# Slots one to three of the second stage get an order of their own on every engine

**Profile.** The page is one execution under the profiler, slowest core; times in us unless marked ns, Lnnn a source line. Parts: engine busy times, 40 slices in busy tenths (PEclk is TensorE's granted clock), DMA queues, the critical chain, the costliest instruction groups (busy, mean ns, idle before and its releaser), DMA issues.

```text
span 724.2 us, 12667 instructions
## 1 busy us (share of the span) xinstructions
PE 707.7 (98%) x3684; PEld 572.1 (79%) x3684; DVE 572.6 (79%) x1171; ACT 377.2 (52%) x1094; POOL 372.9 (51%) x429
## 2 busy tenths in 40 slices
PE   8899999997999999999999999999999999999998
PEld 5455556576888888888888888888888888888876
DVE  4888887665888887888778788877877888778985
ACT  5567754445554645564564456454645554445531
POOL 1568776746435634463464356434734563237533
PEclk9999999999999999999999999999999999999999
DMA  8400104135766676677567656666576656555431
GB/s 312 146 30 30 44 16 146 52 90 160 232 175 170 169 215 157 161 202 198 142 186 206 178 150 186 192 178 165 159 215 168 171 153 206 157 126 150 128 102 73
DMA packets 109284, 110.31 MB, mean 152 GB/s; under 512 B 12577, under 2 KB 78241, under 8 KB 108961
## 3 DMA queue, kind: packets, MB, share of 16 engines
q1 hardware_dynamic: 109216, 109.51, 53.5%
HBM read 69.62 MB, written 39.85 MB: 151 GB/s over the span
## 4 chain that ended last, share of the span: by engine, by line
PE 61%; POOL 10%; issue 10%; DVE 8%; DMA 6%; SPq 3%; ACT 3%; DVEq 0%; ACTq 0%; POOLq 0%
PE pair L1035 14%; PE pair L1036 14%; PE pair L1037 14%; PE pair L1133 4%; DMA pTf<-p_scratch 4%; PE pair L1075 3%; POOL qkr L620 3%; SPq L461 2%; PE pair L1049 2%; DVE qkn L1546 2%; POOL wo_lo L607 2%; DMA p_scratch<-p_blocks 2%; POOL prob L612 1%; PE pair L1092 1%; PE pair L1058 1%
## 5 line engine op out<-in xcount | busy, mean ns | idle before, releaser
L843 ACT ACTIVATE prob<-score,nmax 128x128 f32<-128x128 f32 x256 | 99.8, 391 | 139.8 <-DVE nmax L1511 139.8
L612 POOL TENSOR_TENSOR prob<-prob,erec 128x512 f32<-128x512 f32 x64 | 66.7, 1042 | 111.4 <-DVE erec L1531 111.4
L1035 PE MATMUL pair<-wo_hi,oT_hi 128*128 128x512 f32 x256 | 107.2, 419 | 0.2
L1035 PE MATMUL pair<-wq_hi,nT_hi 128*128 128x512 f32 x256 | 101.2, 395 | 1.3 <-DVE qkn L1546 1.3
L1036 PE MATMUL pair<-wo_lo,oT_hi 128*128 128x512 f32 x256 | 100.5, 393 | 0.0
L1037 PE MATMUL pair<-wo_hi,oT_lo 128*128 128x512 f32 x256 | 100.3, 392 | 0.0
L1037 PE MATMUL pair<-wq_hi,nT_lo 128*128 128x512 f32 x256 | 99.7, 389 | 0.0
L1036 PE MATMUL pair<-wq_lo,nT_hi 128*128 128x512 f32 x256 | 99.6, 389 | 0.0
L1536 DVE TENSOR_REDUCE qkss<-qksq 128x5 f32<-128x640 f32 x64 | 52.4, 819 | 54.9 <-ACT qksq L850 54.6
L850 ACT ACTIVATE qksq<-pair 128x640 f32<-128x640 f32 x64 | 45.0, 703 | 78.5 <-PE pair L1037 78.5
L617 POOL TENSOR_SCALAR qkse<-qkss 128x5 f32<-128x5 f32 x64 | 15.4, 241 | 127.2 <-DVE qkss L1536 126.5
(11 more groups left out here) (171 smaller groups left out, 1695.9 us busy)
## 6 DMA issues: line engine op xcount, KB each, us to landing
qk_scratch<-qk_blocks SPq DMA_DIRECT2D x256, 80.0 KB, 1.9
qkT<-qk_scratch SPq DMA_DIRECT2D x64, 320.0 KB, 3.0
p_scratch<-p_blocks SPq DMA_DIRECT2D x256, 64.0 KB, 1.8
pTf<-p_scratch SPq DMA_DIRECT2D x64, 256.0 KB, 3.4
wq_raw<-in_wq SPq DMA_DIRECT2D x32, 256.0 KB, 4.0
wo_raw<-in_wo SPq DMA_DIRECT2D x32, 256.0 KB, 4.7
wkv_raw<-in_wkv SPq DMA_DIRECT2D x8, 512.0 KB, 4.9
ctxn<-in_ctx_n SPq DMA_DIRECT2D x8, 256.0 KB, 3.3
```

Source lines behind the costliest of these rows:

```text
L612: pool.tensor_tensor(prob[:], prob[:], erec[:].unsqueeze(2).broadcast_to([P, BL, P]), ALU.mult).then_inc(normed, 1)
L843: t = act.activation(prob[:, i, :], score[:, i, :], ACT.Exp, bias=nmax[:, i:i + 1], accum_out=esum[:, i:i + 1])
L1035: pe.matmul(out, l_hi, r_hi, start=start, stop=False)
```

**Starting point.**

- median of three runs: 725.6 us
- profiled execution: 725.99 us, span 724.2 us, mean granted clock 0.998
- busy: PE, PEld, DVE, ACT, POOL: 707.7, 572.1, 572.6, 377.2, 372.9 us
- DMA: 110.31 MB, mean 152 GB/s

**Computes.**

```
x += tanh(g_xattn[0]) * autocorrelation(layernorm(x), ctx)      # 8 heads of 64, FFT, 9 best lags
x += tanh(g_ffn[0])   * (W_base h + b + top-2 of 8 LoRA experts) # h = layernorm(x)
x += tanh(g_xattn[1]) * cross_attention(layernorm(x), ctx)       # 32 query heads, 8 kv heads, 128 wide
x += tanh(g_ffn[1])   * (W h + bias + 8 LoRA adapters, weighted)
```

```
q = rmsnorm(h @ Wq.T) * qw ;  k = rmsnorm(c @ Wk.T) * kw ;  v = c @ Wv.T
p = softmax(q @ k.T / sqrt(128) + mask) ;  out = (p @ v) @ Wo.T
```

**Change tried.** Slots 1, 2 and 3 are taken out of `slot` and get a list of their own, `first_slot`, on GpSimd, ScalarE, TensorE and VectorE. In group 0 the splits for group 1 move: wkv to slot 3, wq to slots 4 (two parts) and 5 (two parts); the loads that follow them move with them to SP's slots 4, 5 and 6. The splits of wo of group 0 spread over slots 1 and 2. SP swaps `read_qk` and `write_probs` in its slots 1 and 2. The products of `base_products(7)` are issued together ahead of project_q(2). `turn_out(7)` writes to another PSUM bank, in slot 3. `turn_qk(2)` goes ahead of `reciprocals(0)`. Later slots keep their order; their conditions that are always true are dropped.

```diff
+    FIRST_WQ_AT = {4: (0, 1), 5: (2, 3)}
...
-            for n in range(1, N - 3):
+            for n in range(1, 4):
+                first_slot(n)
+            for n in range(4, N - 3):
                 slot(n)
...
+        def wkv_at(n):
+            return on(n) and on(n + B) and n == (3 if n < B else n // B * B + WKV_AT)
+        def wq_at(n):
+            if not on(n) or not on(n + B):
+                return ()
+            return (FIRST_WQ_AT if n < B else WQ_AT).get(n % B, ())
...
# SP
-                    if on(n + 1) and (n < 2 or n == N - 2):
+                    if on(n + 1) and n in (2, N - 2):
                         read_qk(n + 1)
                     if on(n - 1):
                         write_probs(n - 1)
-                    if on(n + 1) and 2 <= n < N - 2:
+                    if on(n + 1) and n not in (2, N - 2):
                         read_qk(n + 1)
                     if on(n - 1):
                         read_probs(n - 1)
                     if n > 0 and g + 2 < G:
-                        if b == WKV_AT + 1:
+                        if wkv_at(n - 1):
                             load_wkv(g + 2)
-                        for c in WQ_AT.get(b - 1, ()):
+                        for c in wq_at(n - 1):
                             load_wq(g + 2, c)
...
# GpSimd
+                def first_slot(n):
+                    norm_probs(n - 1)
+                    if n == 1:
+                        low_wo(0, 0)
+                        inverse_norms(3)
+                        low_wo(0, 1)
+                    elif n == 2:
+                        inverse_norms(4)
+                        g_scale(B - 1)
+                        low_wo(0, 2)
+                        low_wo(0, 3)
+                    else:
+                        low_rows(B - 1)
+                        inverse_norms(5)
+                        low_wkv(1)
...
# ScalarE
+                def first_slot(n):
+                    if n == 1:
+                        scale_keys(1)
+                        squares(3)
+                        for h in range(HG):
+                            high_wo(0, h)
+                        exponents(1)
+                    elif n == 2:
+                        scale_keys(2)
+                        high_v(3)
+                        squares(4)
+                        high_probs(0)
+                        high_out(0)
+                        normalise(n2[:], B - 1, g_sc, g_root, g_norm)
+                        scale_keys(3)
+                        exponents(2)
+                    else:
+                        squares(5)
+                        high_rows(B - 1)
+                        exponents(3)
+                        high_probs(1)
+                        high_v(4)
+                        high_wkv(1)
+                        scale_keys(4)
+                        high_out(1)
...
-                high_wkv(1)
-                slots(slot, last_slot)
+                slots(first_slot, slot, last_slot)
...
# TensorE
+                def first_slot(n):
+                    if n == 1:
+                        routed_product(B - 1)
+                    project_q(n + 2, range(CH))
+                    if n == 3:
+                        probs_v(0)
+                    project_kv(n + 2).then_inc(qkv_done, 1)
+                    scores(n)
+                    if n == 3:
+                        turn_out(B - 1)
+                        project_out(0)
                 def slot(n):
-                    if on(n - 3):
+                    if n == 4:
+                        project_q(n + 2, range(CH))
                         probs_v(n - 3)
-                    if n == 1:
-                        base_products(B - 1, (2, 3))
-                        routed_product(B - 1)
-                    if on(n + 2):
+                        project_kv(n + 2).then_inc(qkv_done, 1)
+                    else:
+                        probs_v(n - 3)
                         project_qkv(n + 2)
...
-                base_products(7, (0, 1))
+                base_products(7)
...
# VectorE
+                def first_slot(n):
+                    reciprocals(n - 1)
+                    if n == 1:
+                        turn_probs(0)
+                        sum_squares(3)
+                        mask_and_max(1)
+                        scale_qk(3)
+                        turn_qk(3)
+                        add_routed(B - 1)
+                    elif n == 2:
+                        sum_squares(4)
+                        low_probs(0)
+                        turn_probs(1)
+                        low_v(3)
+                        mask_and_max(2)
+                        low_out(0)
+                        scale_qk(4)
+                        turn_qk(4)
+                    else:
+                        mask_and_max(3)
+                        turn_probs(2)
+                        sum_squares(5)
+                        low_v(4)
+                        low_probs(1)
+                        add_out(0)
+                        scale_qk(5)
+                        turn_qk(5)
+                        low_out(1)
```

More of the change, by code:

```diff
@@ L382, in at, with slots @@
             return slice(n % B * P, (n % B + 1) * P)
-        def slots(slot, last_slot):
-            for n in range(1, N - 3):
+        def slots(first_slot, slot, last_slot):
+            for n in range(1, 4):
+                first_slot(n)
+            for n in range(4, N - 3):
                 slot(n)
@@ L924, in slot @@
                         scale_keys(n)
[L925 to L932, removed]
+                    high_probs(n - 2)
+                    high_v(n + 1)
+                    if wkv_at(n):
                         high_wkv(g + 1)
-                    if following:
-                        for k in WQ_AT.get(b, ()):
-                            high_wq(g + 1, k)
+                    for k in wq_at(n):
+                        high_wq(g + 1, k)
@@ L937, in slot @@
                     if c is not None:
                         high_weights(c)
[L939 to L943, removed]
+                    squares(n + 2)
+                    if n > B and b == WO_AT - 1:
                         high_wo(g, 0)
-                    if on(n):
-                        exponents(n)
@@ L947, in slot @@
-                    if n == 2:
-                        high_rows(B - 1)
+                    exponents(n)
                 def last_slot(n):
@@ L1182, in project_out @@
                     if n == 0:
[L1183 removed]
+                        pe.wait_ge(h_step, ROUTE * B)
                     for h in range(HG):
@@ L1632, in slot @@
                         dve.tensor_tensor(w1[:, c, :], fold_bank, w1[:, c, :], ALU.add).then_inc(we_sum, 1)
-                    if on(n + 2):
-                        sum_squares(n + 2)
-                    if on(n):
-                        mask_and_max(n)
-                    if on(n + 2):
-                        scale_qk(n + 2)
-                        turn_qk(n + 2)
+                    sum_squares(n + 2)
+                    mask_and_max(n)
+                    scale_qk(n + 2)
+                    turn_qk(n + 2)
                     if n == FOLD - 1:
@@ L1753, in _ @@
                 scale_qk(2)
-                slots(slot, last_slot)
+                turn_qk(2)
+                slots(first_slot, slot, last_slot)
 def dft_constants():
```

73 lines of the change are left out of this document (21 added, 52 removed).

**Forecast.** TensorE was taken to bound the kernel, unbroken from scores(6) on, with waits and a low clock before. Scores(6) at 197.0 instead of 201.26, 4.3 us earlier, takes the median from 725.6 to 721.3; range 717.0 to 724.2.

**Outcome.** New time over old: 0.9969, so close to no change.

The changed kernel takes 722.95 us in the median of 12 executions (720.66 to 725.78); the kernel before, run beside it, 725.12. The ratio is 0.9969, with an interval of 0.9957 to 0.9981. That is 2.2 us less. The forecast was 4.3 less, 721.3, with a range that holds the measured time; of the gain itself only half came.

The account below looks back on a forecast made before the run.

Parts of the forecast that it names:

- The order of slots 1 to 3: Slots 1 to 3: no wait at project_q(2), scores(2) at 161.25 instead of 162.56, scores(3) at 168.0 instead of 174.12.
- What is late next: Slots 3 and 4: TensorE waits some 0.2 to 0.5 us; scores(4) at 177.0 instead of 184.33, reciprocals(3) at 178.25.
- The loads: SP's slot 4: 512 KB added ahead of write_qk(6) cost 1.32 us; scores(6) at 197.0 instead of 201.26.
- Rival 2: Clock falls once more after a wait of 1.8 at scores(6): another 1.5 us, 722.8; chance 0.10.
- no stretch at 0.52: Sign in the changed profile: TensorE's low clock, until about 178.4 us before, is gone; it had lost 1.5 us.
- rival 1: Lead kept in full, loads not delaying the exchange or a shorter chain: scores(6) at 195.2, gain 6.1, 719.5; chance 0.24.
- rival 3: No change: the five loads in SP's slot 4 run at 196 GB/s, lead 0.3 us, 725.3; chance 0.12.
- rival 4: Slower: the loads in SP's slot 4 run at 152 GB/s, scores(6) at 203.3, 727.6; chance 0.08.

Follow-up runs that it names:

- base_products(7) alone: The kernel before with all four products of base_products(7) issued together ahead of project_q(2), nothing else changed: 724.96 us, ratio 1.0000.
- loads moved on: The changed kernel with load_wkv(2) in SP's slot 5 and the wq loads in slots 6 and 7, 1 MB left in slot 4: 720.12 us, ratio 0.9926.
- weights' slots alone: The kernel before with the weight splits and loads in their new slots and the old order of everything else: 725.69 us, ratio 1.0015.
- SP's old order: The changed kernel with write_probs(1) again ahead of read_qk(3) in SP's slot 2: 725.23 us, ratio 1.0004.
- the same kernel again: The changed kernel without any edit, run for more executions: 721.49 us in the median of 12, ratio 0.9959.
- filled waits: The changed kernel with additional unread products on TensorE ahead of scores(2), scores(3) and scores(6): 723.39 us, ratio 0.9973.
- more loads: The changed kernel with two wq loads also in SP's slot 4, 2 MB instead of 1.5 ahead of write_qk(6): 724.92 us, ratio 0.9999.

**Why the prediction was right and where it was not.**

*The order of slots 1 to 3.* project_q(2) has no bracket and scores(1) start at 154.85 (forecast 154.84). The scaling of unit 3 on VectorE, read_qk(2) and scores(2) come within 0.15 us of 159.2, 157.75 and 161.25: the first reads

```profile
159.18 0.82 DVE L1578 TENSOR_TENSOR qkn<-pair,qkr 128x640 f32<-128x640 f32 x1 [1.20 <-POOL qkr L631]
```

in VectorE's timeline of after. scores(3) start at 168.58 instead of 168.0, 5.5 us earlier than before. In the long chain over ScalarE the step that was short is the read: issued at 164.11, landed some 0.3 us behind normalise, so that the keys waited for the DMA and not for ScalarE, as its timeline shows:

```profile
166.87 0.82 ACT L765 ACTIVATE n<-xres,g_sc 128x512 f32<-128x512 f32 x1 [0.27 <-POOL g_sc L555]
168.07 0.40 ACT L871 ACTIVATE kT<-qkT,wqk 128x128 f32<-128x128 f32 x1 [0.39 <-DMA qkT<-qk_scratch]
```

I had summed normalise and counted the read as landed by 167.6 at the latest; it landed at about 168.05, 3.9 us after its issue, inside the 2.7 to 4.4 of the earlier trace rows and not at their 3.0.

*What is late next.* The short waits of 0.2 to 0.5 us forecast for TensorE in these slots did not come: scores(4) and (5) have no bracket. scores(4) are 0.8 later than forecast, of which 0.6 is from scores(3). The reciprocals of unit 3 come at 178.72 (forecast 178.25), the loads at 184.55 (184.1).

*The loads.* 9.46 us from the first load to read_qk(6) were measured and 9.37 forecast, and scores(6) start at 197.21 instead of 197.0. That the burst in SP's queue delays write_qk(6) and sets scores(6) holds; that the two numbers agree to 0.1 us is in part luck, as the next paragraph shows. One reading behind it was wrong, too. The forecast took 5.35 us against 3.17 as the mark of the loads, but the 3.17 come from a slot in which no write_probs stands between the write and the read. Where it does and no load has been issued for 10 us, the trace of before has 3.82, so that the loads added 1.5 and not 2.2:

```profile
214.86 1.77 SPq L461 DMA_DIRECT2D qk_scratch<-qk_blocks  x4
...
218.68 0.39 SPq L474 DMA_DIRECT2D qkT<-qk_scratch  x1
```

*The step that failed* is that one number was taken for this term. From SP's timelines:

| profile | ahead of write_qk(6) | first load | read_qk(6) | between, us |
|---|---|---|---|---|
| base_products(7) alone | 1 MB | 189.35 | 196.87 | 7.52 |
| before | 1 MB | 188.03 | 196.08 | 8.05 |
| loads moved on | 1 MB | 184.49 | 194.43 | 9.94 |
| weights' slots alone | 1.5 MB | 189.49 | 197.32 | 7.83 |
| SP's old order | 1.5 MB | 186.71 | 196.05 | 9.34 |
| after | 1.5 MB | 184.55 | 194.01 | 9.46 |
| the same kernel again | 1.5 MB | 185.10 | 195.32 | 10.22 |
| filled waits | 1.5 MB | 184.78 | 195.55 | 10.77 |
| more loads | 2 MB | 184.52 | 196.13 | 11.61 |

In the four profiles of kernels with the new order and 1.5 MB the price is a draw from 9.3 to 10.8, and the forecast's 9.37 is its lower end, taken from one row. The kernel before with the same five loads has 7.83; why its price is lower is open. In single profiles 1 MB (7.5 to 9.9) and 1.5 MB (7.8 to 10.8) overlap: that more loads cost more is shown by the medians of the experiments, not by this table. In the kernel before, scores(6) was not waiting for this transfer and the trace of it could not show what the spread costs. I let only the read's landing vary in the range, not the write's.

*The clock behind it.* Rival 2 had this course, a wait at scores(6) and the clock down once more, at 722.8 and a chance of 0.10. It priced the fall at 1.5 us, and 1.7 was measured; but it let the fall follow a wait of 1.8, where at scores(6) the clock stayed at 1.00 behind 1.69 and 2.11 and fell behind 2.44, 2.80 and 4.37 in the profiles here. The length of one wait doesn't decide alone: in base_products(7) alone it fell behind the 2.46 at scores(2) and stayed at 1.00 behind the 2.94 at scores(3). So "no stretch at 0.52" holds in the profiled execution and, by their mean clocks, in some half of the others. Of the 24 of the two runs of after, 13 have a span of up to 720.9 with a clock of 0.999 or 1.000; ten have 0.995 to 0.998, and one is long, 722.4, at 1.000. The measured median lies between the two courses: 722.95 is nearer to rival 2's 722.8 than to the forecast's 721.3, and the 721.49 of the same kernel again is nearer to the forecast. Which of the two a dozen executions gives is a draw. For the executions without a profile the place is an inference, from their clock and from what the moved loads did to them.

*Rivals 1, 3 and 4* fall for this kernel: the lead was not kept in full, and from 187 to 193 us the table of after has 330 GB/s for all transfers together, not 196 or 152 (and not 396 either). The condition of rival 1, loads that don't hold up the exchange, is met by the kernel without loads in that slot: scores(6) at 194.2 where the rival had 195.2, and 719.48 us where it had 719.5, since a part of the lead goes at the next wait.

The rule of the Trainium skill on which the forecast leaned (DMA: Bandwidth & Descriptors, Queues, rings and completion order: the descriptors of one ring are consumed in ring order) is in line with the traces in its direction: the first part of write_qk(6) lands 1.7 us after its issue with no load ahead, 3.2 to 4.0 with 1 MB, 4.4 to 5.3 with 1.5 and 5.4 with 2. Its size in one execution can't be worked out from the bytes, as the table shows.

**What to carry to other kernels.**

Where a small transfer that somebody waits for is queued behind bulk loads, treat its landing as a range and ask what a late draw triggers; then move the loads to a slot in which nothing is waited for, which here was worth about as much again as the new order was (ratio 0.9931 against 0.9969 and 0.9959, from 1). Before a forecast rests on one profile, look at how the spans and clocks of all executions spread: a kernel with a wait behind which the clock falls in some executions and not in others can have two times, and one profile shows one of them. And take one part alone: in the two single parts tried here, the time won by filling a gap, or by taking work off an engine, ahead of an unchanged chain came back as a wait at the chain's next link.

**What the hardware showed that was not expected.**

The same transfer at the same place took different times from one execution to the next: the last part of a write landed 5.4 us after its issue in one profile of after and 6.4 in the other, by the view of the tile qk_scratch from 184 us on, first of the profile of after and then of the same kernel again:

```profile
DMA to landing us min/median/max: 2.7/5.1/5.4
```

```profile
DMA to landing us min/median/max: 3.0/5.2/6.4
```

Each view holds the write's four parts and read_qk(6), which is the 2.7 and the 3.0. The first three parts land after 5.0 to 5.2 us in both, so it is the tail of the transfer that moves. The trace has 16 landing marks for each DMA, 64 for the write, and they show how small that tail is: in the same kernel again 61 are in by 193.91, and the last three come at 194.82, 195.06 and 195.31; in the kernel with the loads moved on 61 are in by 192.15 and the last three come at 194.00 to 194.41; in after all 64 are in by 194.00, and the last gap is 0.2. So a few of 64 shares hold up the read. It looks as if one of the core's 16 DMA engines were late, but no run shows that, and what holds it up was not found. And work that kept TensorE at 1.00 was no remedy for a late transfer: the filled waits held the clock in 11 of 12 executions, and the time was 723.39.
